# Attention with experts: the second-pass pair goes first in each slot, and new slot tables

### What does this kernel compute?

```python
x = L0_attn_x                                   # (2, 1024, 128)
xn = _layernorm(x, axis=-1)
x = x + _L0_attn_ref(xn, ...) + _L0_ffn_ref(xn, ...)

# _L0_attn_ref, T = 1024, H = 16, L = 4
for i in range(L):
    xn = layer_norm(x, ln1_w[i], ln1_b[i])
    x = x + mha(xn, mask, ...)                  # softmax(q k / sqrt(8) + mask) v, then Wo
    xn = layer_norm(x, ln2_w[i], ln2_b[i])
    h = jax.nn.gelu(xn @ ffn1_w[i].T + ffn1_b[i], approximate=False)
    x = x + (h @ ffn2_w[i].T + ffn2_b[i])
return layer_norm(x, final_w, final_b)

# _L0_ffn_ref: router, best 2 of 8 experts, gates by softmax
h = jax.nn.gelu(xf @ w1[i] + b1[i], approximate=False)
acc + (h @ w2[i] + b2[i]) * gate_i
```

### What does the change do?

In each slot PE now sends the pair first and then the steps of both half slots; before, the steps of the first half slot stood ahead of the pair. After them come, as before, the first content due, the values, and the other contents. All tables are new; beside the order, they change the places of the steps and contents and the distance between `recip` and `norm`. The number of steps, pairs and contents is the same. One row of `pace` and the `recip` and `norm` of each kind of phase are shown; the rest of the tables is replaced in the same manner.

```diff
     "first": dict(
...
-        recip=(88, 3), norm=(93, 13), hi=(30, 48), mid=(35, 52), final=(72, 75)),
+        recip=(88, 4), norm=(95, 16), hi=(29, 51), mid=(34, 54), final=(71, 75)),
     "odd": dict(
...
-        recip=(89, 8), norm=(95, 10), hi=(30, 46), mid=(33, 55), final=(55, 79)),
+        recip=(89, 7), norm=(95, 12), hi=(29, 47), mid=(34, 55), final=(58, 85)),
     "even": dict(
-        pace=("211110200020012120011200110201101212000200202020",
+        pace=("011220011100020202102002020110102220001120002111",
...
-        recip=(90, 5), norm=(94, 11), hi=(32, 43), mid=(33, 49), final=(78, 79)),
+        recip=(88, 5), norm=(94, 12), hi=(29, 43), mid=(33, 49), final=(83, 84)),
     "last": dict(
...
-        recip=(90, 4), norm=(95, 10), hi=(32, 48), mid=(35, 48), final=(80, 95)),
+        recip=(91, 5), norm=(92, 10), hi=(33, 47), mid=(35, 50), final=(80, 95)),
...
                     for s in range(SLOTS):
                         now = SLOTS * j + s
+                        p2_pair(U, par, j, nth, s, (1 - latest, latest))
                         for k in steps_at(b, f, q, j, 2 * s):
                             first_pass_step(U, par, j, nth, k, base + sum(e[0][0] < now for e in contents))
                             latest = P1_STEPS[k][1]
-                        p2_pair(U, par, j, nth, s, (1 - latest, latest))
                         for k in steps_at(b, f, q, j, 2 * s + 1):
                             first_pass_step(U, par, j, nth, k, base + sum(e[0][0] < now for e in contents))
                             latest = P1_STEPS[k][1]
```

More of the change, by code:

```diff
@@ L74 @@
     "first": dict(
[L75 to L78, removed]
+        pace=("110111021101022110010050010001102110020016001001",
+              "022001020200211102020011202002100110020042012000",
+              "102002100012000021101111300214010100003210112100",
+              "000320011003101000311021000130030300121011010003"),
@@ L79 @@
         contents=(
[6 rows of a table removed]
-        gelu=(11, 19, 52, 85), stats2=(5, 18), stats1=(20, 35),
-        recip=(88, 3), norm=(93, 13), hi=(30, 48), mid=(35, 52), final=(72, 75)),
[6 rows of a table added]
+        gelu=(6, 18, 51, 86), stats2=(7, 24), stats1=(21, 35),
+        recip=(88, 4), norm=(95, 16), hi=(29, 51), mid=(34, 54), final=(71, 75)),
     "odd": dict(
[L89 to L92, removed]
+        pace=("301100002000120021101120022012100101101300211111",
+              "121200102111020002100110201110011012022111021010",
+              "012011110110020102002111021301102000022001011202",
+              "220100121101200100102002201202000140200020210011"),
@@ L93 @@
         contents=(
[12 rows of a table removed]
-        gelu=(13, 29, 61, 87), stats2=(2, 14), stats1=(21, 34),
-        recip=(89, 8), norm=(95, 10), hi=(30, 46), mid=(33, 55), final=(55, 79)),
[12 rows of a table added]
+        gelu=(13, 27, 60, 87), stats2=(2, 14), stats1=(20, 35),
+        recip=(89, 7), norm=(95, 12), hi=(29, 47), mid=(34, 55), final=(58, 85)),
     "even": dict(
-        pace=("211110200020012120011200110201101212000200202020",
-              "200002510021001120020010002202001100121102110021",
-              "000012112112200020010300020020012001111111101221",
-              "101210001020020011010102030521021011011100301100"),
+        pace=("011220011100020202102002020110102220001120002111",
+              "200120221102000210200200001410000011112101111012",
+              "010002211112030001030002021001010101211110201301",
+              "011101200020020010102002123402102100102020012000"),
@@ L113 @@
         contents=(
[10 rows of a table removed]
-        gelu=(13, 29, 61, 83), stats2=(1, 16), stats1=(20, 36),
-        recip=(90, 5), norm=(94, 11), hi=(32, 43), mid=(33, 49), final=(78, 79)),
[10 rows of a table added]
+        gelu=(13, 29, 59, 84), stats2=(0, 14), stats1=(19, 36),
+        recip=(88, 5), norm=(94, 12), hi=(29, 43), mid=(33, 49), final=(83, 84)),
     "last": dict(
-        pace=("040010011002011211202001102030001000021121020103",
-              "000112210021010122120021000204002001102110001012",
-              "001200011222110030010040000020004001030211001031",
+        pace=("130001111001110300201120101021110100050100011121",
+              "000013041010000402001031002321000101200100113100",
+              "000002212031101012010021110100100140001402002011",
@@ L130 @@
               "000000000000000000000000000000000000000000000000"),
         contents=(
[6 rows of a table removed]
-        gelu=(13, 25, 67, 84), stats2=(0, 15), stats1=(20, 35),
-        recip=(90, 4), norm=(95, 10), hi=(32, 48), mid=(35, 48), final=(80, 95)),
[6 rows of a table added]
+        gelu=(13, 25, 67, 81), stats2=(1, 15), stats1=(20, 35),
+        recip=(91, 5), norm=(92, 10), hi=(33, 47), mid=(35, 50), final=(80, 95)),
 }
```

### Where does the old version spend its time?

The page is one execution under the profiler, slowest core; times in us unless marked ns, Lnnn a source line. Parts: engine busy times, 40 slices in busy tenths (PEclk is TensorE's granted clock), DMA queues, the critical chain, the costliest instruction groups (busy, mean ns, idle before and its releaser), DMA issues.

```text
span 1405.4 us, 29401 instructions
## 1 busy us (share of the span) xinstructions
PE 1201.6 (85%) x11804; PEld 600.9 (43%) x11804; DVE 983.4 (70%) x2114; ACT 867.5 (62%) x1115; POOL 378.3 (27%) x567
## 2 busy tenths in 40 slices
PE   3687898899888998889988899899988899888864
PEld 2333344445544444444544445444444444443323
DVE  5887677677776777667776677768777677656633
ACT  2055566767666666577567675676666676565742
POOL 3153712322131300322222220423203210133641
PEclk9589899999999999899999999999999999999978
DMA  8210532313240232304333131403423040211110
GB/s 256 87 49 22 183 102 84 110 64 120 82 143 26 84 98 68 111 27 130 108 93 93 64 115 35 148 19 123 122 68 102 21 160 29 67 49 40 48 54 16
DMA packets 108872, 120.14 MB, mean 85 GB/s; under 512 B 12096, under 2 KB 95168, under 8 KB 108736
## 3 DMA queue, kind: packets, MB, share of 16 engines
q1 hardware_dynamic: 100288, 90.38, 20.7%
q0 software_dynamic: 8448, 27.88, 6.5%
HBM read 78.63 MB, written 40.89 MB: 85 GB/s over the span
## 4 chain that ended last, share of the span: by engine, by line
PE 55%; DVE 25%; ACT 9%; issue 5%; DMA 4%; SPq 2%; POOL 1%; POOLq 0%; DVEq 0%; ACTq 0%
DVE mx L1296 17%; PE PS L1042 14%; PE PS L1005 11%; PE PS L1024 7%; ACT PR L830 4%; PE PS L961 4%; PE PS L944 3%; PE PS L964 3%; PE PS L948 2%; PE PS L985 2%; PE PS L1011 2%; DVE st L1186 2%; PE PS L924 1%; ACT hb L812 1%; PE PS L1030 1%
## 5 line engine op out<-in xcount | busy, mean ns | idle before, releaser
L1296 DVE TENSOR_REDUCE mx<-PS 128x1 f32<-128x512 f32 (+3 forms) x1280 | 753.6, 632 | 261.3 <-PE PS L1011 173.1
L830 ACT ACTIVATE PR<-PS 128x1024 f32<-128x1024 f32 (+3 forms) x768 | 596.0, 808 | 320.4 <-PE PS L1030 209.2
L1005 PE MATMUL PS<-Kop,Qop 64*128 64x512 bf16 (+3 forms) x1536 | 386.7, 339 | 102.5 <-DVE mx L1296 95.3
L1042 PE MATMUL PS<-PR,vbuf 128*32 128x512 f32 (+3 forms) x3072 | 336.8, 508 | 1.3 <-ACT PR L830 1.3
L1024 PE MATMUL PS<-Qop,Kop 64*128 64x512 bf16 (+3 forms) x1536 | 313.9, 334 | 16.0 <-ACT PR L830 10.4
L1005 PEld LDWEIGHTS PS<-Kop,Qop 64*128 64x128 bf16 x1536 | 107.4, 95 | 338.4 <-DVE mx L1296 257.6
L1024 PEld LDWEIGHTS PS<-Qop,Kop 64*128 64x128 bf16 x1536 | 97.3, 94 | 161.1 <-issue 74.3
L1011 PE MATMUL PS<-idb,mk 64*128 64x64 bf16 (+1 forms) x1536 | 164.3, 203 | 0.0
L1030 PE MATMUL PS<-idb,mk 64*128 64x64 bf16 x2048 | 147.8, 192 | 0.0
L1011 PEld LDWEIGHTS PS<-idb,mk 64*128 64x128 bf16 x1536 | 126.9, 97 | 45.5 <-issue 4.6
L631 POOL CAST mp<-negm 128x16 bf16<-128x16 f32 x64 | 16.5, 258 | 482.3 <-DVE negm L1303 482.2
(11 more groups left out here) (104 smaller groups left out, 1111.1 us busy)
## 6 DMA issues: line engine op xcount, KB each, us to landing
Qop<-qst SPq DMA_DIRECT2D x64, 256.0 KB, 2.7
Kop<-kst SPq DMA_DIRECT2D x64, 256.0 KB, 3.2
kst<-parts SPq DMA_DIRECT2D x32, 256.0 KB, 2.9
qst<-parts SPq DMA_DIRECT2D x16, 384.0 KB, 2.5
kst<-parts SPq DMA_DIRECT2D x32, 128.0 KB, 2.4
qst<-parts SPq DMA_DIRECT2D x16, 256.0 KB, 2.7
Qop<-mrow SPq DMA_DIRECT2D x256, 3.0 KB
onum<-osb SPq DMA_DIRECT2D x256, 16.0 KB
```

Source lines behind the costliest of these rows:

```text
L830: act.activation(PR[:, c % 4, :, 0:n], PS[:, 2 * (c % 2):2 * (c % 2) + 2, 0:n], ACT.Exp)\
L1005: last = pe.matmul(PS[:, bank, n * e:n * e + n], Qop[r, par, a, P * i:P * i + P], Kop[r, kb, a, 512 * c:512 * c + n], start=e == 0, stop=n ...
L1042: last = pe.matmul(PS[32 * h:32 * h + 32, 4, q0 - 512 * qh:512], vbuf[:, par, kt, h, :], PR[:, 2 * (t % 2) + h // 2, h % 2, 0:n], start=t ...
L1296: dve.tensor_reduce(mx[:, par, i, 2 * heads[0] + j:2 * heads[-1] + j + 1:2, c], PS[:, bank, 0:n * len(heads)].rearrange("p (h n) -> p h n" ...
```

### How long did it take before?

| | |
|---|---|
| time, median of 3 runs | 1409.22 us (1408.23 to 1413.84) |
| profiled execution | 1407.19 us, span 1405.4 us |
| PE busy | 1201.6 us (85%) |
| DVE busy | 983.4 us (70%) |
| ACT busy | 867.5 us (62%) |
| POOL busy | 378.3 us (27%) |

### What was expected?

PE was taken to set the pace, with some 110 us of standing still to win, mostly bank waits. Order -5 us, reciprocals' transfer -6 us, 2 us given back: -9 us in sum, so 1400 us, range 1380 to 1424.

### Faster or slower?

New time over old: 1.0105, so slower.

The changed kernel takes 1425.84 us against 1409.02 us: ratio 1.0105, 95% interval 1.0072 to 1.0138, so slower by about 1%. One of its four runs, at a granted clock of 0.642, took 1692.38 us; the ratio goes by the other three, 1422.82 to 1426.96 us with a median of 1424.72 us. Range and sign of the forecast both missed.

The account below looks back on a forecast made before the run.

Parts of the forecast that it names:

- Range and sign of the forecast: Whole kernel: 1400 us, range 1380 to 1424; faster 0.47, within half a per cent 0.27, slower 0.26.
- the order priced at -5 us: PE's bank waits, 95.3 us: grouped pair, values and contents give DVE time, unbroken steps cost; -5 us net, within 20.
- The step on the exponentials: PE's waits for the exponential, only 10.4 us: sending the pair earlier helps ACT, which has slack, not PE directly.
- The term for the reciprocals' transfer: Normalise waits 22.2 us in five waits, holding up maxima; more slots in the odd phase save PE about 6 us.
- The 2 us that looser spacing was to cost: New tables: looser spacing elsewhere gives back 2 us of the transfer's gain of about 6 us.
- the old order could already place all steps behind the pair: Order within a slot: the old one allowed this too, so the new order is no new freedom; no size given.
- the way to be slower, at 1425 us: Runs of three and more steps stall PE on DVE in a few slots per unit, about 0.5 us more each.

### Why was the prediction wrong?

- **The main cause.** The change is two that pull apart. The new order alone, on the old tables, took 1443.7 us (ratio 1.0211); the new tables alone, in the old order, took 1388.68 us (0.9826); together 1424.72 us (1.0105). Moving the second-pass pair out from between the steps of its two half slots costs about 30 us on the old tables and 36 us on the new, because the pair was the work that PE did while DVE emptied a bank. With the same new tables PE's waits for a maximum are 87.0 us in the old order and 109.5 us in the new: at the third or later step of an unbroken run they rose from 21.6 to 82.0 us, at all other steps they fell from 65.4 to 27.5 us. PE's waits for an exponential rose from 11.5 to 18.1 us. Both together are 29 of the 36 us by which the profiled span grew; the other 6 us are busy time of PE, at a mean granted clock of 0.947 instead of 0.953. That the pair leads is the small part: with the pair behind all steps instead, the steps as unbroken as in the changed kernel, it took 1421.13 us and waited 115.7 us for maxima, 84.1 us of them within runs.
- **The step that failed: the order priced at -5 us.** The prediction held that the new order cuts both ways: pair, values and contents now stand together and give DVE time to empty both banks, but a slot's steps come in one run. It took the two as nearly equal, -5 us net, within 20 us either way. The credit was there, 38 us on the new tables by the waits above; the runs cost 60 us, and the term for them was sized too small. DVE's time to empty two banks is no use once they are empty, and a run of three or four steps needs cover inside it. Two banks, 632 ns a maximum and 339 ns a step were all on the page of the kernel before; by these two a third step in a run has to wait for about one maximum less one step, some 0.3 us (an estimate). The trace has 0.51 us for each of the 160 waits within runs. In one slot of an even phase of the changed kernel two steps ran side by side in 0.38 us, and the third waited 0.78 us; with the same tables in the old order it waited 0.48 us. The sum should have carried this as a cost in every slot with more than two steps: the changed kernel has 211 places for such a wait, the kernel before has 94.
- **The step on the exponentials.** The prediction said that sending the pair earlier helps ACT, which has slack, and not PE directly; a cost to PE was not counted. At the head of the slot the pair stands in front of the steps: in that same slot it waited 0.54 us for an exponential while a step bank was free, and DVE stood still 0.47 us behind it. The Trainium skill, "PSUM — Partial Sum Buffer", section "Engine vs sequencer instructions", says that matmuls start and complete in program order; the trace agrees in this wait, with these 0.54 us in which no step behind the pair started, and differs where a pair had nothing to wait for (the last section has such a place), where the measurement decides. Over the whole span this is the 6.6 us by which the waits for an exponential rose.
- **The tables, priced at -6 us for the transfer with 2 given back.** The term for the reciprocals' transfer was right: `recip` and `norm` moved alone, with one content that the move needs, gave 1404.21 us, ratio 0.996 (0.9931 to 0.999); the normalise's wait fell from 22.2 to 10.5 us and PE's waits for a maximum from 95.3 to 88.8 us. The 2 us that looser spacing was to cost did not show: the tables as a whole gave about 24 us in the old order. By subtraction some 18 us of them come from the places of steps and contents, which the prediction left out of the sum. Which of these places gave it stays open.
- **What was right, and what was luck.** The prediction said that the old order could already place all steps behind the pair, so that the new one adds no freedom, and that runs of steps would be the way to be slower, at 1425 us. That this figure is so near the time is luck: 16 us at 0.5 us a wait is one wait for each of the 32 units, where the prediction's own words were a few slots of each. The trace has 98 more such waits than the kernel before, about three a unit, and 58 us more of them; 44 us less waiting at other steps took most of it back. The range ended less than 1 us short of the time of 1424.72 us.
- **The clock had a share.** In that slot the granted clock fell to 0.50 behind the longer waits and the next content took 2.07 us instead of 1.16 us. Three odd phases of the kernel before, with the same work and idle times of 15.6 to 16.2 us, were busy 147.97 us at a mean clock of 1.00 and 152.34 us at 0.97. By this an even phase at 0.96 instead of 0.98 loses about 3 us (an estimate from these two). Against the kernel before this covers the loss of that even phase, 2.4 us, and none of the loss of the odd phases. Against the new tables in the old order the even phases lose idle time too: 11.7 and 11.9 us there, 15.1 us in the new order.
- **What does not settle by itself.** Two kernels that kept the pair first and broke the runs elsewhere had PE wait only 87.0 and 92.3 us for maxima, and yet took 1420.61 and 1436.63 us: the one drew contents ahead of their inputs, the other took the values from between two contents (PE's wait of the feed-forward's first matmul for its normalised input went from 4.6 to 12.2 us). PE's idle time ahead of all work other than steps, pairs and values went from 68.4 us to 92.9 and 97.1 us. With a maximum of 392 ns instead of 632 ns, over every other column, the kernels before and after took 1334.12 and 1334.25 us. That does not show that the loss goes with DVE's time for a maximum: PE still waited 11 us more for maxima after the change, and was busy 8.9 us less. Why it was busy less was not tried.

### What carries over to other kernels?

Where one engine's work stands in a fixed order, work that depends on nothing nearby is a filler: before moving it, say which wait it covers now and what will cover it then. With two buffers and a consumer slower than the producer (here 632 ns against 339 ns), count the places where three writes stand in a row and give each a price; free time ahead of a run pays back only a part (here 38 us of 60 us). When a change brings a new order and new tables in one, time each alone: here one was worth -24 us and hid more than half of the other's loss.

### What did the runs show of the hardware?

A wait of a few tenths of a microsecond can cost a second time through the clock. Below are busy time and granted clock of the changed kernel around one slot of an even phase, ahead of the fall and at the lower clock. The columns are the stretch and its length, the busy time (instructions) of PE, its weight loads, DVE, ACT and POOL, the granted clock, the DMA share and GB/s.

```profile
757.60:761.70 4.10, 2.22 (x14) 1.27 (x15) 3.56 (x14) 3.24 (x5) 1.05 (x1) 1.00 0.41 131
761.70:765.10 3.40, 3.40 (x20) 2.38 (x19) 1.52 (x4) 0.32 (x1) 0.00 (x0) 0.50 0.00 0
```

PE had been busy 2.22 of 4.10 us, and then ran at 1.2 instead of 2.4 GHz. With the same tables in the old order it was busy 2.64 of 3.70 us in this place and kept the full clock:

```profile
738.20:741.90 3.70, 2.64 (x17) 1.51 (x16) 3.63 (x14) 3.16 (x5) 1.05 (x1) 1.00 0.46 149
741.90:745.10 3.20, 3.20 (x32) 2.73 (x31) 2.82 (x8) 1.02 (x1) 0.00 (x0) 1.00 0.00 0
```

The Trainium skill, "TensorE: Matmul & The Clock Gate", section "What's actually happening", says that the clock goes by how busy the engine has been of late; the trace agrees, and here PE was not idle ahead of the fall but busy for half the time.

Matmuls on different halves of the array's rows can overtake one another. In the changed kernel a pair follows a first-pass step of two score matmuls, each on 64 rows; the pair's first matmul (L1024) started ahead of the step's second (L1005):

```profile
755.07 0.27 PE L1005 MATMUL PS<-Kop,Qop 64*128 64x256 bf16 x1
755.08 0.23 PE L1024 MATMUL PS<-Qop,Kop 64*128 64x128 bf16 x1
755.18 0.27 PE L1005 MATMUL PS<-Kop,Qop 64*128 64x256 bf16 x1
```

A row maximum over 256 elements took 418 ns where they were every other column of a PSUM bank, and 421 ns where they stood side by side (two heads of 128, in the kernel before), so the stride of two cost DVE nothing that shows.
